# Between the last attention and the first expert product: x of the last group in another buffer, copies shared by two engines, identity products in the waits

## The edit

- SyncE loads the x of the last group into `x_in[0]`, as soon as group 14 has been transposed out of it, where before it loaded it into the group's own row buffer after the scatter out of that buffer; GpSimd then adds the base from `x_in[0]` into the row. GpSimd adds both halves ahead of `scale_row`.
- Of the last group, VectorE normalises the second tile and copies the second half of the transposed rows (`normalise_last`, `last_h2T`); ScalarE did both.
- VectorE's split of the first W1 quarter, and with it the load of the third quarter, move behind `phase_b`.
- TensorE gets `keep_busy` in the waits of the tail, the last gate product is cut in two around the counts, and the identity products after the tail are fewer.
- ScalarE scales row block 3 of the first expert, where VectorE did.

```diff
@@ SyncE
             last[0]()
-            after[0]()
+            bank, n = ring_use("tp", ((GROUPS - 3) // 2, (GROUPS - 3) % 2), "XT", 1)
+            sp.wait_ge(tp_full[bank], n + 1)
+            sp.dma_start(x_in[0][:, :, :], x_rows[:, (GROUPS - 1) * GT:GROUPS * GT, :]).then_inc(row_loaded[1], 16)
             last[2]()
-            sp.wait_ge(w1_ready, 1)
-            load_w1(sp, 0, 2, 0)
             after[2]()
...
             sp.wait_ge(xr_loaded[0], 16)
+            sp.wait_ge(w1_ready, 1)
+            load_w1(sp, 0, 2, 0)
@@ GpSimd
                     r = row[p1][:, t, 0:D]
-                    pool.tensor_tensor(r, r, tgbo[:, :], ALU.add).then_inc(row_based, 1)
+                    loaded = r
+                    if is_fixed(I) and g1 == GROUPS - 1:
+                        loaded = x_in[0][:, t, :]
+                        if t == 0:
+                            pool.wait_ge(row_scattered[p1], (GROUPS // 2 - 1) * 32)
+                            pool.wait_ge(out_stored[p1], (GROUPS // 2 - 1) * 16)
+                    pool.tensor_tensor(r, loaded, tgbo[:, :], ALU.add).then_inc(row_based, 1)
...
                 base_after(0)
+                base_after(1)
                 scale_row()
-                base_after(1)
@@ ScalarE
                 normalise2(0)
-                normalise2(1)
                 gate_exponentials()
                 h2T_copy_end(0)
-                h2T_copy_end(1)
                 split1(1, 16)
...
             with act.If(n0 > 2):
+                first_rows(3)
                 first_upper(2)
@@ VectorE
+                def normalise_last():
+                    g2, p2 = num(I, -2), par(I, -2)
+                    dve.wait_ge(scaled2, g2 * 3 + 3)
+                    dve.wait_ge(h2T_ready, g2 * 2)
+                    dve.tensor_scalar(h2[:, 1, :], row[p2][:, 1, 0:D], row[p2][:, 1, C_RSTD:C_RSTD + 1],
+                                      row[p2][:, 1, C_NMR:C_NMR + 1], ALU.mult, ALU.add).then_inc(h2_ready, 1)
+                def last_h2T():
+                    bank, n = ring_use("tp", I, "H2T", 1)
+                    dve.wait_ge(tp_full[bank], n + 1)
+                    dve.tensor_copy(h2T[:, 2:4, :], tp[bank][:, :].rearrange("p (c k) -> p c k", c=2)).then_inc(h2T_ready, 1)
...
                 stats_after()
+                _, _, _, gate_last, *_, top, last_slots, normalise_last, last_h2T = end
+                normalise_last()
                 gate()
-                split1(0, 1)
+                last_h2T()
                 cumulative_after()
                 slots_after()
-                _, _, _, gate, *_, top, last_slots = end
-                gate()
+                gate_last()
                 top()
                 last_slots()
...
             dve.wait_ge(phase_b, 1)
             n0 = blocks_of(dve, 0)
+            split1(0, 1)
...
                 first_row(2)
-                first_row(3)
@@ TensorE
-                def gate_logits():
+                def gate_logits(tiles=range(GT)):
...
-                        ones_by(totals, run[:, :], True, False)
...
+                    ones_by(totals, run[:, :], True, False)
                     ones_by(totals, oh[:, 0, :], False, False)
...
                 h2_t(0)
                 h2_t(1)
+                pe.wait_ge(x1_ready, GROUPS * 2)
+                keep_busy(4)
                 gate_logits()
+                keep_busy(1)
                 _, _, h2_t, _, _, _, gate_last, _, _, count_last = end
                 h2_t(0)
                 h2_t(1)
+                keep_busy(2)
+                gate_last([0])
                 count_tokens()
                 count_last(False)
-                gate_last()
+                gate_last([1])
+                keep_busy(5)
                 count_last(True)
...
-            keep_busy(20)
+            keep_busy(16)
             pe.wait_ge(phase_b, 1)
             n0 = blocks_of(pe, 0)
-            keep_busy(12)
+            keep_busy(10)
...
-                if j in (2, 3):
-                    pe.wait_ge(row_turned, j - 1)
+                if j == 2:
+                    pe.wait_ge(row_turned, 1)
                 else:
-                    pe.wait_ge(first_scaled, (1, 2, 0, 0, 3)[j])
+                    pe.wait_ge(first_scaled, (1, 2, 0, 3, 4)[j])
...
-                keep_busy(2)
+                keep_busy(1)
             for_blocks(pe, n0, first_turn)
-            keep_busy(4)
             pe.wait_ge(w1_ready, 1)
```

More of the change, by code:

```diff
@@ L1512, in stages @@
                 return (pt_lower, row_max, ctx_lower, gate, sums, xnT_lower, q_lower, residual, cumulative, slots_of_tokens,
-                        stats_of_rows, top, last_slots)
+                        stats_of_rows, top, last_slots, normalise_last, last_h2T)
             def body(I, batch, batch1):
                 (pt_lower, row_max, ctx_lower, gate, sums, xnT_lower, q_lower, residual, cumulative, slots_of_tokens,
-                 stats_of_rows, _, _) = stages(I, batch, batch1)
+                 stats_of_rows, *_) = stages(I, batch, batch1)
                 pt_lower(0)
@@ L1543, in tail @@
             def tail(last, after, end):
-                pt_lower, row_max, ctx_lower, gate, sums, _, _, residual, cumulative, slots_of_tokens, stats_of_rows, _, _ = last
+                pt_lower, row_max, ctx_lower, gate, sums, _, _, residual, cumulative, slots_of_tokens, stats_of_rows, *_ = last
                 pt_lower(0)
@@ L1557, in tail @@
                 gate()
-                pt_lower_after, _, ctx_lower, gate, _, _, _, residual_after, cumulative_after, slots_after, stats_after, _, _ = after
+                pt_lower_after, _, ctx_lower, gate, _, _, _, residual_after, cumulative_after, slots_after, stats_after, *_ = after
                 for j in range(3):
@@ L1934, in gate_logits @@
                     bank, n = ring_use("acc", I, "GATE", 0)
-                    freed("acc", I, "GATE", 0)
-                    pe.wait_ge(h2T_ready, num(I, -2) * 2 + 2)
-                    for t in range(GT):
+                    if tiles[0] == 0:
+                        freed("acc", I, "GATE", 0)
+                        pe.wait_ge(h2T_ready, num(I, -2) * 2 + 2)
+                    for t in tiles:
                         for c in range(DC):
@@ L1940, in gate_logits @@
                                              gwT[:, c, :], start=(c == 0), stop=(c == DC - 1))
-                    last.then_inc(acc_full[bank], 1)
+                    if tiles[-1] == GT - 1:
+                        last.then_inc(acc_full[bank], 1)
                 def project(t):
```

## What the kernel has to compute

```python
x = x + jnp.tanh(g_xattn[0]) * _L0_xattn_ref(_layernorm(x, axis=-1), ctx_1024, fside_BxS2_0, mask_BxS2_bk0, ...)
x = x + jnp.tanh(g_ffn[0]) * _L0_ffn_ref(_layernorm(x, axis=-1), ...)

# in _L0_ffn_ref, with x reshaped to (4096, 512):
logits = x @ gate_w.T + gate_b
probs = jax.nn.softmax(logits, axis=-1)
idx = jnp.argmax(probs, axis=-1)
top_prob = jnp.max(probs, axis=-1)
one_hot = jax.nn.one_hot(idx, E, dtype=jnp.int32)
pos = jnp.take_along_axis(jnp.cumsum(one_hot, axis=0), idx[:, None], axis=1)[:, 0] - 1
keep = pos < capacity
buf = buf.at[idx, safe_pos].add(x * keep[:, None].astype(x.dtype))
hdn = jax.nn.relu(jnp.einsum('ecd,edf->ecf', buf, w1) + b1[:, None, :])
eout = jnp.einsum('ecf,efd->ecd', hdn, w2) + b2[:, None, :]
out = eout[idx, safe_pos] * (top_prob * keep.astype(x.dtype))[:, None]
```

## Baseline

| what | value |
|---|---|
| median of 3 runs | 1157.02 us (1154.66 to 1158.31) |
| profiled execution: time, span of the core | 1155.95 us, 1154.1 us |
| TensorE busy, of the span | 1102.0 us, 95% |
| VectorE, ScalarE, GpSimd busy | 59%, 45%, 28% |
| TensorE's share of the chain that ended last | 84% |
| mean granted TensorE clock | 0.98 |

### Profiler output for the unedited kernel

How to read it: one execution, slowest core, us unless ns; L and a number is a source line. 1 busy time by engine, 2 the same in 40 slices (tenths; PEclk the granted TensorE clock), 3 DMA queues, 4 the chain that set the end, 5 groups by cost and what they waited for, 6 DMA issues and landing times.

```text
span 1154.1 us, 20592 instructions
## 1 busy us (share of the span) xinstructions
PE 1102.0 (95%) x6972; PEld 1005.1 (87%) x6972; DVE 684.7 (59%) x1199; ACT 523.4 (45%) x809; POOL 320.0 (28%) x396
## 2 busy tenths in 40 slices
PE   6889999999999999889999899999999999999996
PEld 6689999999999999688888789988989999998985
DVE  4466777777777776635356653356633363335773
ACT  5365555556666665432333443225523322323551
POOL 4335666666666666430001000001000010001000
PEclk9899999999999999979999999999999999999999
DMA  9841222222222121135226442236452225224640
GB/s 335 292 146 56 74 74 74 73 80 85 74 73 86 64 73 52 44 119 184 93 75 238 149 141 73 79 115 236 154 183 74 74 79 165 75 74 154 214 165 17
DMA packets 66365, 135.19 MB, mean 117 GB/s; under 512 B 4059, under 2 KB 4201, under 8 KB 66213
## 3 DMA queue, kind: packets, MB, share of 16 engines
q1 hardware_dynamic: 61317, 120.31, 31.0%
q0 software_dynamic: 4720, 12.83, 2.9%
q10 hardware_dynamic: 176, 0.07, 0.0%
HBM read 101.42 MB, written 34.49 MB: 118 GB/s over the span
## 4 chain that ended last, share of the span: by engine, by line
PE 84%; issue 4%; DVE 3%; ACT 2%; DMA 2%; POOL 1%; ACTq 0%; DVEq 0%; POOLq 0%; SPq 0%
PE sc L1808 12%; PE sc L1809 12%; PE sc L1810 12%; PE acc L1808 12%; PE acc L1810 11%; PE acc L1809 11%; PE tp L1835 4%; PE sc L1860 2%; PE tp L1875 1%; PE tp L1810 1%; PE tp L1808 1%; PE tp L1809 1%; PE tp L1913 1%; PE sc L1815 1%; ACT ctxTh L985 1%
## 5 line engine op out<-in xcount | busy, mean ns | idle before, releaser
L1154 ACT ACTIVATE hid<-sc,b1T 128x320 f32<-128x320 f32 (+2 forms) x169 | 88.1, 524 | 311.0 <-PE sc L1810 238.1
L862 POOL DMA_INDIRECT out_dram<-xr x27 | 26.9, 998 | 610.9 <-DVE xr L1711 605.3
L1648 DVE CAST hidT1h<-hid 128x256 fp32r<-128x256 f32 (+2 forms) x64 | 24.7, 385 | 139.7 <-ACT hid L1154 133.8
L701 POOL TENSOR_TENSOR s<-s,mx 128x1232 f32<-128x1232 f32 x32 | 72.3, 2260 | 47.5 <-DVE mx L1365 47.4
L710 POOL TENSOR_TENSOR s<-s,rden 128x1232 f32<-128x1232 f32 x32 | 72.0, 2252 | 32.4 <-DVE rden L1414 32.4
L1808 PE MATMUL acc<-xnTl,WqTh 128*128 128x256 f32 x256 | 74.8, 292 | 1.6 <-DVE xnTl L1422 1.6
L1810 PE MATMUL acc<-xnTh,WqTh 128*128 128x256 f32 x256 | 72.4, 283 | 0.0
L1809 PE MATMUL acc<-xnTh,WqTl 128*128 128x256 f32 x256 | 72.3, 283 | 0.0
L1648 DVE CAST hidT0h<-hid 128x256 fp32r<-128x256 f32 (+2 forms) x64 | 24.7, 386 | 79.3 <-ACT hid L1154 79.3
L947 ACT ACTIVATE PT0h<-tp 128x512 fp32r<-128x512 f32 x48 | 28.5, 595 | 84.8 <-PE tp L1835 84.7
L1808 PE MATMUL sc<-hBT0l,W11h 128*128 128x320 f32 (+2 forms) x192 | 61.7, 321 | 1.7 <-ACT hid L1154 1.5
(11 more groups left out here) (305 smaller groups left out, 3684.2 us busy)
## 6 DMA issues: line engine op xcount, KB each, us to landing
raw_w<-in_L_ffn_w_dram SPq DMA_DIRECT2D x64, 1024.0 KB, 6.5
dispatched_rows<-row SPq DMA_DIRECT2D x1, 10320.0 KB, 33.6
xr<-dispatched_rows SPq DMA_DIRECT2D x7, 1290.0 KB, 8.0
x_in<-in_x_dram SPq DMA_DIRECT2D x16, 512.0 KB, 4.9
row<-in_x_dram SPq DMA_DIRECT2D x16, 512.0 KB, 3.7
out_dram<-row SPq DMA_DIRECT2D x16, 512.0 KB, 2.8
raw_w<-in_L_xattn_Wkv_w_dram SPq DMA_DIRECT2D x2, 1024.0 KB, 9.0
b2b<-in_L_ffn_b_dram SPq DMA_DIRECT2D x8, 256.0 KB, 4.7
```

Of the source, the lines that this page charges most:

```text
L701: pool.tensor_tensor(st, st, mx[p][:, t, :].unsqueeze(2).to_broadcast([P, HEADS, KEYS]), ALU.subtract).then_inc(s_shifted, 1)
L862: pool.indirect_dma_start(out_flat, bass.IndirectOffsetOnAxis(ap=xr[odd][:, b, C_TOK:C_TOK + 1].bitcast(I32), axis=0), xr[odd][:, b, 0:D], ...
L1154: act.activation(dst, up_out(j, k, h, alone), ACT.Relu, bias=b1T[:, bass.ds(col + j, 1)]).then_inc(hid_made, 2 // parts_of(k))
L1648: dve.tensor_copy(hi, hid_of(j, k)).then_inc(hid_hi, 1)
```

## A guess before measuring

TensorE bounds the kernel except from about 465 to 520 us, where a serial chain runs through all engines. Terms there gain 6.2 us, 1.2 us given back: 5 us gained, 1152.0 us, range 1148.8 to 1155.4.

## On the chip

Change in run time: -0.46%.

The median went from 1156.08 us (13 runs, 1152.56 to 1161.43) to 1150.76 us (13 runs, 1146.86 to 1153.44). The ratio is 0.9954, 95% interval 0.9941 to 0.9966: 0.34 to 0.59% faster, or 5.3 us.

A forecast was written before the change was run, and what follows sets the result against it.

The forecast's parts named there:

- The x of the last group frees the norm scale, 1.5 us: GpSimd, group 14: with x in another buffer both base additions end before the variance, so the norm scale saves 1.5 us.
- GpSimd's copy beside VectorE's split, 1.9 us: GpSimd's 128x8 copy takes 2.06 us beside VectorE's W1 split, its neighbours 0.20; moving the split behind the last scatter gains 1.9 us.
- The last gate product at full clock, 2 us: TensorE's last gate product, 3.56 us at clock 0.50: half moved before the counts, identity products, second engine for normalisation and copy; 2 us.
- Fewer identity products at the first transposes, 0.8 us: First expert rows: transposes start behind identity products; fewer of them, and one row moved to ScalarE, gain 0.8 us.
- GpSimd's back-to-back dispatches cap the gain of the last scatter at about 4.5 us: GpSimd's two dispatches, some 4 us each, stand back to back, capping the last scatter's gain at about 4.5 us.
- TensorE's idle ahead of the rows lets the clock fall, 0.7 us: A TensorE idle of some 3 us before the last rows arrive may let the clock fall, costing about 0.7 us.

## Review

### Why the prediction was right on the time, and wrong in adding the identity products to the rest

The forecast was 1152.0 us (1148.8 to 1155.4), 5 us gained; measured were 1150.76 us and 5.3 us (3.9 to 6.8 by the interval).

**The main cause.** The gain is a shorter serial hand-over from the last attention group to the first expert product: from VectorE's variance of group 14 to the first expert product it took 35.20 us before and 30.52 us after. In the traces shorter waits make most of it, not the identity products: with those in the tail taken out of the kernel after, the stretch is 30.82 us (31.6 us if the row loads had not landed 0.74 us sooner) and the ratio 0.9950 (0.9931 to 0.9969), against 0.9954 (0.9941 to 0.9966) with them. Three waits are shorter in that kernel too: GpSimd's norm scale behind its base addition (1.50 us), GpSimd's copy beside the split (1.87 us), and the end of the stretch, from the last scatter to the first product (9.93 us there, 11.29 us before). Counted from the last softmax sum ahead of the variance, it took 56.75 us before, 53.45 us after, 53.88 us after without the identity products, and 55.94 us in the kernel before with the identity products alone.

The measured times do not part the two so cleanly. The identity products alone, added to the kernel before, gave a ratio of 0.9969 (0.9954 to 0.9984), 3.6 us, of which their trace shows 0.8 us by the softmax sum and 2.2 us by the variance; where the rest comes from was not found. So the identity products alone and the other parts without them each give most of the gain in time, and the two do not add up.

**The parts overlap; no part put back alone costs what it saves on the spot.** Put back alone, the late x cost 1.37 us where it acts and 0.69 us at the first product (ratio 0.9967), the split in the tail (with the second copy of the transposed rows back on ScalarE) 1.56 us at the running count and 0.67 us at the first product (0.9983). The split moved alone gave nothing in time (0.9995): its last scatter came 1.78 us sooner, and half of that went again because VectorE then stood at the load of a row block. The x moved alone was not run, nor the row block on ScalarE or the fewer identity products behind the tail, so the time is not divided among the parts.

Point by point:

- *The x of the last group frees the norm scale, 1.5 us.* Right on the spot: it started 1.75 us behind its variance, now 0.25 us. It is not always won. Of four profiled kernels that load x late, three made the norm scale wait 1.57 to 1.75 us, with the variance 3.27 to 3.42 us behind the issue of that load; in the fourth, with TensorE's clock at half behind the token counts, on products that the variance waits for and that load does not, the variance came 5.38 us behind it and the wait was 0.25 us. In the kernel after the clock was at half there as well: counted from the last softmax sum the norm scale started at 23.18 us, and at 23.30 us before, so that in this pair of traces nearly all of the 1.5 us went again ahead of the variance.
- *GpSimd's copy beside VectorE's split, 1.9 us.* Right: 2.06 us to 0.19 us, and 1.74 us with the split back in the tail. This is the rule in the Trainium skill, SBUF — State Buffer, "Who interferes with whom": a VectorE instruction with two SBUF inputs contends with a GpSimd instruction that reads SBUF. The trace agrees: the split reads two SBUF tiles, and beside VectorE's copy out of PSUM (491.64 to 492.33) GpSimd's copy took 0.19 us.
- *The last gate product at full clock, 2 us.* This step failed. On the spot it was under-sized: from the start of the running count's addition to that of the last one-hot mask it went from 7.11 us to 4.11 us, and without the identity products in the tail 2.46 us of that was lost again. But the sum added it to the other terms, and beside them the identity products, the part of it that was taken out, were worth 0.30 us at the end of the stretch, and nothing that the time shows. GpSimd was still busy with the scatter of the group before, so that the last scatter came only 1.20 us later without them; another 0.74 us was covered by row loads that landed sooner (3.60 against 4.34 us from the first transposes to the first product).
- *Fewer identity products at the first transposes, 0.8 us.* Partly: from the scaling of the first row to its transposes it went from 1.47 to 0.87 us. From the transposes to the first product it stayed at 4.34 us, as row block 2 was taken up 5.70 us behind the issue of the loads, 4.68 us before.
- *GpSimd's back-to-back dispatches cap the gain of the last scatter at about 4.5 us.* Right: the mask came 5.64 us sooner, the scatter 4.22 us. Without the scatter of group 14 it came another 0.85 us sooner.
- *TensorE's idle ahead of the rows lets the clock fall, 0.7 us.* Did not happen: the clock had fallen at 496 us already, among the identity products, was back at 1.00 from 503 us on, and stood there in the transposes. TensorE idled for 1.5 us ahead of the rows, not 3 us.

That the sum came out is partly luck. The failed steps partly cancel: a gate term too high at the end of the stretch, and the cost of a clock fall that did not come. The sum also gave back too little for its own cap: the three terms ahead of the last scatter make 5.4 us, a cap at 4.5 us takes 0.9 us of them, and with 0.7 us for the clock 1.6 us goes back, not 1.2 us, which leaves 4.6 us. The stretch gives 4.7 us of the 5.3 us counted from the variance and 3.3 us counted from the softmax sum; one trace of each kernel does not show which is nearer to the median execution.

### What to carry to other kernels

In a serial hand-over through several engines, a term that is right on the spot is not yet a gain at the end: ask which queue takes up the slack (here GpSimd's dispatch took 1.26 of 2.46 us). Measure such a change between two marks of the trace, since whole executions of this kernel scatter by more than it brings; try an earlier first mark too, as the variance itself came 1.4 us later behind the softmax sum in one of these two traces. Run both each part alone and all but one: here the identity products gave 3.6 us alone and nothing measurable on top of the rest. Look for a small GpSimd operation that takes ten times as long as its twin: here moving the VectorE instruction with two SBUF operands away gave it back 1.87 us, which moved alone did not show in the time (0.9995).

### What the runs showed of the hardware

- The clock fell to half behind a busy stretch: TensorE was busy for 5.17 of the 6 us to 496 us and for all 6 us behind it, at 0.50, on 128-column identity products and counts of 8 and 16 columns. Identity products kept the clock up through the last gate product (without them it fell ahead of it), but did not keep it up for good.
- At half clock identity products hold up what stands behind them: ten passes took 2.31 us where the clock fell early among them (1.79 us in the kernel after, where it fell later) and the counts behind them started 0.5 us later behind their mask.
- The clock is half in a different place from profile to profile, with the same instructions: in the attention products ahead of the stretch for 3.4 us in the kernel before, and for 6.8 us in the kernel after (worked out from the granted clock in windows of 1 us). Where it lies moves one chain against the other: the variance came 3.3 or 5.4 us behind the issue of the same load.
- The row loads of the first expert took 4.7 to 5.8 us until VectorE could take up block 2, with the same five loads in SyncE's queue. Why was not found.
